# Adaptive-norm block: modulation rows computed in four groups instead of six pairs, and the next batch's statistics and centering one quad earlier

## The diff under test

The twelve rows now form four groups: the first pair alone, four rows, four rows, and two. The rows of a group of four lie at partitions 0, 32, 64 and 96 of one bank. One group is multiplied after each of the first three batches, and VectorE finishes it in the next batch as before. Group 2's weights are loaded after batch 0 and group 3's after batch 1. The statistics (VectorE) and the centering (ScalarE) of the next batch are issued after quad 0 instead of quad 1, in both engines' order; on VectorE they stand ahead of the finishing of the modulation rows. The transposes stay where they were.

```diff
-    MOD_GROUPS = ((1, 2), (3, 4), (5,))
+    MOD_GROUPS = ((1,), (2,), (3,))
...
-        mods = Modulation(k, st, [[(layer, n) for n in pair] for layer in range(2)
-                                  for pair in ((SA, CA), (GA, SB_), (CB, GB))],
+        mods = Modulation(k, st, [((0, SA), (0, CA)), ((0, GA), (0, SB_), (0, CB), (0, GB)),
+                              ((1, SA), (1, CA), (1, GA), (1, SB_)), ((1, CB), (1, GB))],
...
                 mods.load_w(sp, 1)
-                mods.load_w(sp, 2)
...
-                for g in range(1, 6):
+                for g in range(1, 4):
                     mods.wait_stored(sp, g)
...
-                        if b + 1 < B and j == 1:
+                        if b + 1 < B and j == 0:
                             center(b + 1)
...
-                        if b + 1 < B and j == 1:
+                        if b + 1 < B and j == 0:
                             statistics(b + 1)
```

## The computation

```python
mod = (_silu(L0_c) @ L0_wmod).reshape(L0_c.shape[0], 6, 1, -1)      # 4 batches x 6 rows x 512
sa, ca, ga, sb, cb, gb = (mod[:, 0], ..., mod[:, 5])
ga = (2 * (ga >= 0) - 1) * jnp.maximum(jnp.abs(ga), 0.25)           # gb alike
h = _layernorm(x, axis=-1) * (1 + ca) + sa                          # x: 4 x 512 x 512
x = x + ga * _L0_attn_ref(h, ...)                                   # begins with h @ Wqkv.T
...
mod = (_silu(L1_c) @ L1_wmod).reshape(...)                          # the same for the second layer
```

## Where the time went without the edit

| | |
|---|---|
| time, median of three runs | 2517.76 us (2516.69 to 2523.09) |
| the profiled execution's own time, its span | 2531.68 us, 2530.0 us |
| granted TensorE clock, mean | 0.939 |
| busy share: PE, PEld, DVE, ACT, POOL | 90%, 65%, 47%, 29%, 27% |
| the first stage, 0 to 230 us: matmuls of the modulation rows | 24.01 us busy, 96 instructions |

### Its profile

One profiled execution on the slowest core, in us unless ns is written; L12 is line 12 of the kernel. 1 busy time (PEld: TensorE's weight loads), 2 busy tenths in 40 slices (PEclk: granted clock), 3 DMA queues, 4 the chain that ended last, 5 costly groups with the idle time before them and its releaser, 6 DMA issues. The chain is left out here.

```text
span 2530.0 us, 30699 instructions
## 1 busy us (share of the span) xinstructions
PE 2272.0 (90%) x10175; PEld 1640.1 (65%) x10176; DVE 1182.8 (47%) x1942; ACT 742.0 (29%) x1287; POOL 676.7 (27%) x572
## 2 busy tenths in 40 slices
PE   6997999898999999999999999999968875999970
PEld 4664444356877788888788898878745543566640
DVE  3343888566565443435544333444755852111114
ACT  4223666423322222222322222222223221121211
POOL 1002666543124411112222111212630412000016
PEclk8998999998999999999999999999988886999995
DMA  6546766232235533333344333334634315212225
GB/s 258 200 157 169 216 189 160 87 109 73 116 142 180 186 144 151 109 155 143 144 160 142 152 120 124 133 141 160 230 88 148 108 46 220 94 66 66 65 76 179
DMA packets 115839, 354.60 MB, mean 140 GB/s; under 512 B 9680, under 2 KB 10064, under 8 KB 99280
## 3 DMA queue, kind: packets, MB, share of 16 engines
q1 hardware_dynamic: 92320, 284.64, 32.9%
q0 software_dynamic: 16080, 54.28, 5.9%
q10 hardware_dynamic: 7360, 14.68, 1.5%
HBM read 236.43 MB, written 117.00 MB: 140 GB/s over the span
## 5 line engine op out<-in xcount | busy, mean ns | idle before, releaser
L1324 POOL TENSOR_TENSOR e_w_lo<-e_w_raw,e_w_hi 128x512 fp32r<-128x512 f32 x192 | 262.8, 1369 | 945.9 <-ACT e_w_hi L1541 944.4
L1385 PE MATMUL e_h<-e_x_hi,e_w_hi 128*128 128x512 f32 (+1 forms) x1024 | 366.3, 358 | 28.6 <-DVE e_w_lo L1652 16.5
L1387 PE MATMUL e_h<-e_x_hi,e_w_lo 128*128 128x512 f32 (+1 forms) x1024 | 363.4, 355 | 0.0
L1386 PE MATMUL e_h<-e_x_lo,e_w_hi 128*128 128x512 f32 (+1 forms) x1024 | 363.4, 355 | 0.0
L1662 DVE CAST e_g_hi<-e_g_raw 128x640 fp32r<-128x640 f32 (+1 forms) x192 | 98.6, 513 | 551.7 <-ACT e_g_raw L1533 551.2
L1424 PE MATMUL e_y<-e_w_hi,e_g_hi 128*128 128x512 f32 x832 | 330.3, 397 | 2.7 <-POOL e_w_lo L1324 2.5
L1425 PE MATMUL e_y<-e_w_lo,e_g_hi 128*128 128x512 f32 x832 | 324.8, 390 | 0.0
L1426 PE MATMUL e_y<-e_w_hi,e_g_lo 128*128 128x512 f32 x832 | 324.3, 390 | 0.0
L1533 ACT ACTIVATE e_g_raw<-e_h,e_b_sb 128x512 f32<-128x512 f32 (+1 forms) x256 | 155.9, 609 | 461.4 <-PE e_h L1387 450.2
L1385 PEld LDWEIGHTS e_h<-e_x_hi,e_w_hi 128*128 128x128 f32 x1024 | 196.3, 192 | 61.1 <-issue 14.6
L1541 ACT ACTIVATE e_w_hi<-e_w_raw 128x512 fp32r<-128x512 f32 x192 | 121.3, 632 | 371.9 <-PE e_y L1426 365.1
(11 more groups left out here) (308 smaller groups left out, 3096.9 us busy)
## 6 DMA issues: line engine op xcount, KB each, us to landing
e_w_raw<-in_w SPq DMA_DIRECT2D x96, 1024.0 KB, 6.9
dispatch<-e_bproj SPq DMA_DIRECT2D x8, 4096.0 KB, 18.0
qk_parts<-a_parts SPq DMA_DIRECT2D x16, 1024.0 KB, 4.3
ctx_t<-in_wmod SPq DMA_DIRECT2D x12, 1024.0 KB, 8.2
e_wgu<-in_wgu SPq DMA_DIRECT2D x8, 1408.0 KB, 17.2
a_stacks<-qk_parts SPq DMA_DIRECT2D x20, 512.0 KB, 7.6
dispatch<-zero_rows POOLq DMA_DIRECT2D x10, 1024.0 KB, 11.3
ctx_t<-dispatch SPq DMA_DIRECT2D x8, 1280.0 KB, 7.9
```

The source lines that it names most:

```text
L1324: pool.tensor_tensor(w2l[:, c % 2, :], w2_raw[:, c // GROUP % 2, c % GROUP, :], w2h[:, c % 2, :].bitcast(F32), ALU.subtract).then_inc(w2_s ...
L1385: pe.matmul(out, wh[:, c, :], xh[:, c, rows], start=(c == 0), stop=False)
L1386: pe.matmul(out, wh[:, c, :], xl[:, c, rows], start=False, stop=False)
L1387: mm = pe.matmul(out, wl[:, c, :], xh[:, c, rows], start=False, stop=(c == KC - 1))
```

## On the chip

Change in run time: -0.51%.

The change made the kernel faster: ratio 0.9949, 95% interval 0.9937 to 0.9961. The medians of the comparison are 2510.64 us after and 2523.85 us before, 13.2 us apart. The profiled execution has a span of 2514.3 us (before 2530.0), a mean clock of 0.940 (0.939) and the same counts of modulation matmuls (96).

A forecast was written before the change was run, and what follows sets the result against it. The prediction took TensorE's queue and its three stalls to bound the projection stage; multiplies 7, stalls 8 and clock 3 us sum to 18 us off 2517.8, giving 2500 us, range 2494 to 2511.

The forecast's parts named there:

- Multiplies: Modulation on TensorE's queue: with four rows side by side, five pair times of 3.5 us become three, 7 us less.
- Stalls: TensorE's three waits for the centering before its transposes, 9.1 us: centering one quad earlier saves 8 us together.
- the first and third stalls go: Centering one quad earlier, about 5.6 us ahead, removes TensorE's first and third waits before its transposes, 4.7 us together.
- the way to no gain: Early centering holds ScalarE and VectorE, loading weights delay part stores, new bank stalls cancel the gain: 2518 us; within 0.3%: 0.10.
- Clock: Granted clock falls behind each of the three centering stalls, costing about 0.6, 1.6 and 1.7 us; 3 us come back.

## Review

### Why the prediction was right, and where its sum was off

The forecast was 2500 us, 18 us faster, with a range of 2494 to 2511. The direction was right and all three terms brought a gain, and the median of 2510.6 us lies inside the range by 0.4 us. That margin says little: the forecast started from 2517.8 us, and the kernel before measured 2523.9 in the comparison. As a saving, 13.2 us came of 18 (ratio 0.9949, 0.9937 to 0.9961), and in the traces attention's scores start 14.1 us sooner.

**Main cause.** The transposes no longer wait for the centering, and with the waits go the falls of the clock behind them. Moving statistics and centering alone shortens the first stage by 14.5 us (ratio 0.9960, 0.9944 to 0.9976), as much as the whole change (14.4 us): 8.1 us of waits and four falls of the clock, 1.7 us each. The four groups alone shorten it by 7.1 us (ratio 0.9989, 0.9973 to 1.0005). Together they don't add, because the faster kernel meets its own DMA queue.

- **Multiplies, 7 us forecast, 6.8 measured: right.** Rows at four column positions run side by side: 32 instructions take 3.6 us where they took 7.0, twice, 6.8 us in all. The evidence was already in the profile before, in attention's context product, 8 like instructions in 1.06 us. With the rows multiplied one after another the same 32 instructions take 8.8 us.
- **Stalls, 8 us forecast, 4.5 measured: the step that failed.** TensorE's waits for the centering, 9.1 us, became 4.6 us of waits for PSUM banks. I took the early centering to leave only the banks that VectorE's row finishing frees late. That part was right to a tenth: a 1.0 us wait in batch 1. But "the first and third stalls go" holds only for the first. ScalarE can't write the next high part until the part store two quads back (the DMA of its high and low parts to memory) has landed. In batch 1 that store sat behind 5 MB of loads in the sync queue and took 12.0 us; an undisturbed one takes 4.3, and this one took 8.1 before the change. ScalarE waited 4.8 and 4.2 us in batches 1 and 2, and TensorE 1.5 and 2.1 us more for banks. Before the change ScalarE came late to this point because of the centering, and nothing waited for this store. With the four groups alone it took 11.7 us, and still nothing waited. The prediction named it only as the way to no gain.
- **Clock, 3 us forecast, 3.4 measured: the size right, in part by luck.** The forecast counted three falls at 0.6, 1.6 and 1.7 us and expected most of them back. The first was read too short: the clock stayed low to about 55 us (0.78 over 53 to 58), and the fall cost 1.7 us like the others. There was a fourth as well, behind a 1.9 us wait in batch 3, which the sum left out. Of these 6.8 us two falls came back, those of batches 0 and 1; the one of batch 2 stayed behind its 2.1 us wait (0.58 over 4 us), and the one of batch 3 stayed too.
- **Adding the terms.** Against the kernel with the earlier centering alone, the groups save 6.8 us and bring 3.6 us of bank waits and two falls of the clock, 1.7 us each. The shorter multiply starts batch 1 3.5 us sooner, while the first of the loads is issued at the same moment as without it, about 3.7 us after the multiplies start. So this load is 7.2 us ahead of the batch's first part store instead of 10.6, and the store takes 12.0 us instead of 8.1. With the weight loads moved behind the batch's second part store (which lets the load of x out 5.2 us sooner as well), the store takes 4.3 us, the bank waits fall from 4.6 to 1.0 us, the two falls of the clock go, and the stage shortens by 21.6 us, the full 7.1 + 14.5 (ratio 0.9932, 0.9907 to 0.9956). That settles the loads as the cause, weights and x together, and not VectorE, which the profile names as the releaser.

What stays open: why the same 1.9 us wait in batch 3 is followed by a fall of the clock in four kernels (before, after, the groups alone, and the rows one after another: 0.88 over 14 us) and not in the two others (1.00). Those two are the ones in which no earlier wait of the batches was followed by a fall. The late loads' effect on the clock there was not foreseen. How much of a stage's gain reaches the whole time is also unsure at this noise: with the groups alone, and with the centering alone, the interval of the whole time ends just short of what the stage saved.

### What to carry to other kernels

When a stall is removed, look at what its victim will wait for next, above all buffers that a DMA must drain: list what stands ahead of that store in the same queue and how long before it that was issued, and issue bulk prefetches behind the stores that the pipeline needs soon. Two gains that are each real alone may not add when both bring work forward onto the same queue, so try each alone and both together. Follow a named releaser one engine further back before blaming it: here VectorE freed the bank, but it had waited for ScalarE, and ScalarE for a store.

### What the runs showed of the hardware

- Matmuls with few stationary columns overlap when neighbours in the queue go to different column positions; when they go to the same one, only the ends of the runs overlap. The 32 instructions of four rows, all four chunks of a row in turn, took 8.8 us, between 3.6 (side by side) and the 13.8 that no overlap would give (32 x 0.43). The last pair, 16 instructions, took 5.3 us against 3.6. Both fit an overlap of about four instructions at each change of row: 32 - 3 x 4 = 20 steps of 0.43 us are 8.6 us, and 16 - 4 = 12 are 5.2. That number is read from these two cases only.
- The granted clock does not follow the length of a wait alone: around the same 1.9 us wait it stood at 0.88 over 14 us in four kernels and at 1.00 in two others, a difference of 1.7 us. Behind the same 4.4 us wait the fall cost 1.7 us before the change and 3.4 with the groups alone (0.57 over 8 us); behind the 2.5 us wait of batch 2 it cost 1.7 us before the change and nothing with the groups alone (1.00 over 11 us).
- A store waits for what stands ahead of it in its queue. Behind the same 5 MB of loads it took 8.1 us when the first of them was issued 10.6 us before it, 12.0 when that was 7.2 us, and 4.3 with none of them ahead. All are 1 MB stores on the sync queue.
